# Second attention layer: V's second half projected half ahead of step 6's wait for the stacks, half at step 8

### What does this kernel compute?

```python
def _L0_attn_b_ref(x, Wq, bq, Wk, bk, Wv, bv, Wo, bo):
    ...
    def proj(W, b):
        h = x @ W.T + b
        return h.reshape(B, S, N_HEADS, D_HEAD).transpose(0, 2, 1, 3)
    Q = rope(proj(Wq, bq))
    K = rope(proj(Wk, bk))
    V = proj(Wv, bv)
    scores = jnp.einsum('bhqd,bhkd->bhqk', Q, K) / math.sqrt(D_HEAD)
    causal = jnp.tril(jnp.ones((S, S), dtype=bool))
    scores = jnp.where(causal[None, None], scores, jnp.float32(-jnp.inf))
    attn = jax.nn.softmax(scores, axis=-1)
    out = jnp.einsum('bhqk,bhkd->bhqd', attn, V)
    out = out.transpose(0, 2, 1, 3).reshape(B, S, N_HEADS * D_HEAD)
    return out @ Wo.T + bo
```

### What does the change do?

`project` can now make a part of its 24 products. The first 12 of V's second half for the next group are made at the start of step 6, before the wait for the stacks; the other 12 stay at step 8, now with the same eight score pieces woven between 12 products. Since the bank is taken up earlier, the order of the bank list changes: V's second half comes directly after its first half.

```diff
-                    FILLS += [("p", nx, 2, 0), ("v", nx, 0), ("p", nx, 2, 1), ("n", nx, 0), ("v", nx, 1)]
+                    FILLS += [("p", nx, 2, 0), ("p", nx, 2, 1), ("v", nx, 0), ("n", nx, 0), ("v", nx, 1)]
...
-            def project(it, m, k, weave=()):
+            def project(it, m, k, weave=(), begin=0, end=3 * KT):
                 key = ("p", it, m, k)
-                fill_acquire(pe, key)
-                pe.wait_ge(q["split"][m], it + 1)
+                if begin == 0:
+                    fill_acquire(pe, key)
+                    pe.wait_ge(q["split"][m], it + 1)
                 dst = PJ_bank[:, fill_slot(key), :]
                 at = 0
-                for n in range(3 * KT):
+                for n in range(begin, end):
                     kt, (w, x) = n // 3, terms(m)[n % 3]
...
-                    while at < len(weave) and (at + 1) * 3 * KT <= (n + 1) * len(weave):
+                    while at < len(weave) and (at + 1) * (end - begin) <= (n - begin + 1) * len(weave):
                         score_piece(*weave[at])
                         at += 1
...
                     if s == 6 and more:
+                        project(it + 1, 2, 1, begin=0, end=3 * KT // 2)
                         stacked(it + 1)
                     keys_by_queries(it, s, (0, 1))
...
                         if s == 8:
-                            project(it + 1, 2, 1, scored[at:at + S_WOVEN])
+                            project(it + 1, 2, 1, scored[at:at + S_WOVEN], begin=3 * KT // 2, end=3 * KT)
                             at += S_WOVEN
```

### Where does the old version spend its time?

One profiled execution on the slowest core, in us unless ns is written; L12 is line 12 of the kernel. 1 busy time (PEld: TensorE's weight loads), 2 busy tenths in 40 slices (PEclk: granted clock), 3 DMA queues, 4 the chain that ended last, 5 costly groups with the idle time before them and its releaser, 6 DMA issues. The chain is left out here.

```text
span 6180.7 us, 77390 instructions
## 1 busy us (share of the span) xinstructions
PE 4604.0 (74%) x28836; PEld 2597.3 (42%) x28836; DVE 4086.3 (66%) x9293; ACT 2494.2 (40%) x5579; POOL 983.9 (16%) x725
## 2 busy tenths in 40 slices
PE   5615676666585666776665799589997989997898
PEld 2303343333333333333333354355563455554354
DVE  5989888898816888888897122576664366664123
ACT  3614666666604666666666000123332023333000
POOL 1101100111001111101110000333431234421000
PEclk7656666666696666666666899699999989998999
DMA  1000000000030000000000400200003100003201
GB/s 48 8 1 9 9 9 4 9 9 4 32 100 22 9 9 9 10 7 7 9 4 33 162 11 23 90 14 28 23 20 105 49 24 23 21 23 105 101 0 55
DMA packets 99582, 190.60 MB, mean 31 GB/s; under 512 B 8690, under 2 KB 58482, under 8 KB 98164
## 3 DMA queue, kind: packets, MB, share of 16 engines
q1 hardware_dynamic: 99188, 185.49, 8.6%
HBM read 135.13 MB, written 50.33 MB: 30 GB/s over the span
## 5 line engine op out<-in xcount | busy, mean ns | idle before, releaser
L918 ACT ACTIVATE junk<-a_arena 128x1024 bf16<-128x1024 f32 (+6 forms) x1792 | 1458.2, 815 | 385.2 <-DVE a_arena L1070 350.4
L742 PE MATMUL bank<-KS,QS 96*128 96x512 f32 (+2 forms) x704 | 344.1, 572 | 538.7 <-DVE a_arena L1010 264.1
L784 PE MATMUL bank<-QS,KS 97*128 97x512 f32 x576 | 404.3, 702 | 294.8 <-ACT a_arena L926 294.8
L1799 DVE TENSOR_REDUCE b_arena<-bank 128x1 f32<-128x512 f32 (+3 forms) x768 | 408.1, 555 | 316.0 <-PE bank L1490 179.8
L926 ACT ACTIVATE a_arena<-bank 128x512 f32<-128x512 f32 x576 | 327.4, 591 | 606.0 <-PE bank L789 518.1
L1686 ACT ACTIVATE b_arena<-bank 128x512 f32<-128x512 f32 (+3 forms) x768 | 339.6, 491 | 511.1 <-PE bank L1518 267.3
L1264 POOL TENSOR_TENSOR a_arena<-a_arena,halves 128x4 f32<-128x4 f32 (+1 forms) x64 | 118.3, 1848 | 2499.1 <-DVE a_arena L1028 2499.1
L809 PE MATMUL bank<-a_arena 128*32 128x128 f32 x4608 | 335.9, 404 | 239.4 <-DVE a_arena L1152 237.1
L1881 POOL CAST QK_B<-b_arena 32x1024 fp32r<-32x1024 f32 x256 | 418.2, 1634 | 558.7 <-DVE b_arena L1782 523.9
L241 PE MATMUL bank<-f_all 128*128 128x512 f32 x1024 | 483.4, 594 | 0.0
L1010 DVE TENSOR_SCALAR_CACHE_REDUCE a_arena<-bank 128x1024 f32<-128x1024 f32 (+6 forms) x448 | 356.5, 823 | 112.1 <-PE bank L743 82.5
(11 more groups left out here) (231 smaller groups left out, 8645.7 us busy)
## 6 DMA issues: line engine op xcount, KB each, us to landing
b_arena<-in_b_w SPq DMA_DIRECT2D x48, 512.0 KB, 3.2
a_arena<-n_L_attn_a_hidden_states SPq DMA_DIRECT2D x32, 512.0 KB, 3.7
f_all<-x SPq DMA_DIRECT2D x32, 512.0 KB, 12.2
b_arena<-x SPq DMA_DIRECT2D x32, 512.0 KB, 4.3
f_all<-in_f_w SPq DMA_DIRECT2D x8, 1184.0 KB, 10.6
a_arena<-in_a_wq SPq DMA_DIRECT2D x16, 512.0 KB, 3.5
ot<-a_arena SPq DMA_DIRECT2D x128, 64.0 KB, 1.7
a_arena<-in_a_wo SPq DMA_DIRECT2D x16, 512.0 KB, 7.2
```

Source lines behind the costliest of these rows:

```text
L742: pe.matmul(dst[:, c:c + w], q, keys[:, c:c + w], start=True, stop=(c + w < n))
L784: pe.matmul(dst.rearrange("p (h n) -> p h n", h=HG), a_KS[0:97, par, kt * P:kt * P + P], a_QS[0:97, par, :, i * P:i * P + P], start=True, ...
L918: act.activation(a_junk[:, m % 2, 0:n], a_S[:, K % 2, where], ACT.Sign, bias=a_t[:, K % 2, k, x:x + 1], scale=-1.0, accum_out=a_acc[:, K % ...
L1799: dve.tensor_reduce(mxp[:, p, x:x + 1], S_bank[:, n % 2, 0:w], mybir.AxisListType.X, ALU.max).then_inc(q["s_free"], 1)
```

### How fast was the old version?

| what | before |
|---|---|
| time, median of 3 | 6182.64 us (6182.03 to 6189.06) |
| the profiled execution's own time | 6182.54 us |
| its span | 6180.7 us |
| TensorE busy | 4604.0 us (74%) |
| VectorE busy | 4086.3 us (66%) |
| ScalarE busy | 2494.2 us (40%) |
| GpSimd busy | 983.9 us (16%) |

### What was expected?

TensorE was taken to set the pace in attention b. 6182.6 - 38 + 4 - 35 = 6114 us with the clock's gain, 6149 us without; as some groups may still fall, 6122 us was forecast, range 6105 to 6152.

### What happened to the run time?

Faster: a run takes 0.98% less time than it did.

The changed kernel takes 6124.6 us (median of 4 executions, 6119.94 to 6128.49) against 6182.44 us before: ratio 0.9902, 95% interval 0.9887 to 0.9917. The two medians lie 57.8 us apart, a quotient of 0.9906, which is inside the interval. The profiled execution took 6119.94 us, its span is 6118.1 us, 62.6 us under that of before (6180.7 us).

The account below looks back on a forecast made before the run.

Parts of the forecast that it names:

- The wait and what fits into it: Ahead of step 6: TensorE idles 5.66 us a group for GpSimd's stacks, whose release stays; 12 products, 2.7 us, fit in.
- 38 us from step 8, 4 given back: Step 8: 12 products fewer save 2.7 us in 14 groups; TensorE-VectorE hand-over returns 0.3 us a group.
- 35 us from the clock: Behind step 6's wait: 2.5 us a group saved if the clock mostly stays up after 2.9 us idle, 6 in 10.
- full and no recovery of the clock: Whole kernel: 6114 us if the clock's gain behind step 6's wait comes, 6149 us without it.
- The slower side: Early projection-bank hold and denser weaving cost TensorE over 3.5 us a group, 6195 us; slower by over 0.2%: chance 0.03.

### Why was the prediction right?

The measured cause: the change saves about as much by the products that leave step 8 as by keeping TensorE's clock up behind the wait for the stacks ahead of step 6 (the pause, from here on). In the traces of before and after, the stretch with step 8 in it, from the turning of V's first half to that of its second, is 32.1 us shorter over the 14 groups. The stretch behind the pause, up to the turning of V's first half, is 31.1 us shorter. Together that is 63.2 us, and the spans differ by 62.6 us. Each half was also measured alone. With 12 products left out and the long pause kept, the kernel was 40.3 us faster (28 to 49), and the stretch with step 8 was 31.2 us shorter. With 22 thrown-away products in the pause and step 8 as before, it was 37.5 us faster (28 to 48), and the stretch behind the pause was 32.7 us shorter. The two times add up to more than the 57.8 us of the whole change, the two stretches to about the 63.2 us; so the halves are alike in size, but their exact sizes by time are not known.

**The wait and what fits into it: right.** The prediction said that TensorE idles about 5.4 us in each of 14 groups (5.66 us on average) until GpSimd has written the stacks, that this release does not move, and that 12 products of 0.228 us fit in. The pause is 2.7 us after the change (2.9 on average, as forecast), and TensorE still goes on 0.1 us after GpSimd's last cast.

**38 us from step 8, 4 given back: right, a little too large.** 34 us net were forecast, 32.1 were read. What is given back in step 8 is 6 us and not 4: a pair of woven score pieces takes 1.28 us in the group looked at, where three products fewer would have left 1.13. That the hand-over between TensorE and VectorE over two score banks costs this is likely, but not shown.

**35 us from the clock: the size of a fall is right, its condition is not.** The prediction took 2.5 us a group for running at 0.50 behind the pause, and said that the clock would probably stay up because the pause becomes short. A fall costs 1.5 to 3.9 us, read from the stretch that takes 4.74 us at full clock and 6.3 to 8.6 otherwise; over the 14 groups before, that is 100.5 - 14 x 4.74 = 34 us. But a short pause does not by itself save it. In the 12 groups that are not the first of a batch, with a pause of 2.5 to 2.7 us, the clock fell in none in one trace of the changed kernel and in 6 in another. It fell in all 12 when 12 thrown-away products stood in the pause and step 8 was left whole; that kernel was only 10.7 us faster. The first groups of the batches, with pauses of 4.0 to 5.1 us, lost it in all three traces.

That the median of 6124.6 us came so near to the forecast of 6122 us is therefore in part luck. The forecast lay between full and no recovery of the clock (6114 and 6149 us), and so do the executions, from 6117 to 6143.5 us; how often the clock falls in an execution decides between them, and no row of the kernel before showed that.

The Trainium skill, page "TensorE: Matmul & The Clock Gate", section "HAM oscillation — how this bites in real kernels", describes a kernel whose waits between bursts of matmuls throttle TensorE anew in each turn of the loop. The trace of before agrees: the granted clock was 0.50 behind each of the 14 waits. The Trainium skill, page "TensorE: Matmul & The Clock Gate", section "Part 1: The HAM clock gate", says that the chip judges the activity in windows that run on by themselves, so that when the clock changes varies between runs. Two executions of one kernel with 2 and 8 falls fit that; no run here shows the windows themselves.

**The slower side did not come.** The prediction's way to a slower kernel was the early hold of a projection bank and the denser weaving. The new bank order alone measured a ratio of 1.0001 (0.9991 to 1.0010), and in the changed kernel no wait on a projection bank was added: outside the two stretches a group takes 55.3 us, as before. The denser weaving cost the 6 us above, and not the 49 us (3.5 us a group) that a slower kernel would have needed.

**What stays open:** which instant of a pause of 2.7 us decides whether the clock falls. The instructions of a group from step 9 to the pause are the same in the changed kernel and in the kernel with 12 thrown-away products; their loops differ in period (88.7 us with the clock up, and 92.5 us). Shifting the pause within the loop wasn't tried.

### What carries over to other kernels?

Independent work put into a wait of TensorE can pay twice: once where it came from, and once in the work behind the wait, if that no longer runs at half clock. Read the second from the same instructions behind the wait (here 4.74 against 6.3 to 8.6 us), and don't count on it while a pause is left: with about 0.5 us left the clock stayed up in all 12 such groups, with 2.7 us left it did so in all, half or none of 12. When work is taken out of a woven stretch, the rest can take longer than the sum of what is left: here 6 of 38 us were given back.

### What did the runs show of the hardware?

- The clock can fall after the pause is over. In the kernel with 12 thrown-away products, behind 2.70 us of idling, the first two matmuls took 0.70 us as at full clock, and the granted clock was 0.59 in the stretch that began about 1 us after the pause, with TensorE busy throughout.
- In the kernel with 22 thrown-away products a pause of 1.84 us was followed by a fallen clock too (in the first group of the first batch: 6.27 us to the turning), and one of 2.68 us was not (first group of the second batch: 4.75 us). In both groups the clock had been at 0.50 and had come up only about 5 and 6 us before the pause (0.56 in the stretch from 4080 to 4082 us with the pause from 4086.4, 0.95 from 5010 to 5012 us with the pause from 5015.8).
- How long the clock stays down varies: the same instructions took 6.3 to 8.6 us where it had fallen, 4.74 us where it had not. By the granted clock in the kernel before, TensorE stayed at 0.50 for about 3 us in one group (work from 4176.29 us, 0.59 in the stretch from 4178 to 4180 us, then 1.00) and for about 10 us in another (work from 5589.55 us, 0.50 until 5598, 0.60 in the stretch from 5598 to 5600 us).
- The changed kernel's executions spread over 26 us (6117 to 6143.5), those of the kernel before in the same set over 9 us (6182 to 6191). Between two profiled executions of the changed kernel, 6119.94 and 6143.5 us, the falls read in their traces account for 17.5 of the 23.6 us.
